# Taking layer 1's row maxima off the scores on VectorE in 33 of 48 steps, and the switch's key sums on GpSimd

## The diff under test

In layer 1, 33 of a slot's 48 steps no longer add the maxima in the bank: VectorE adds the negated maximum to the scores on their way from the bank to `P`, and ScalarE takes the exponential there in place. For this a product with one column of the maxima, repeated 128 times, puts them on all 128 partitions of bank 5, and ScalarE copies them as `shifts` (float32) and one row of them to `lifts`. The other 15 steps (`LIFTED`) keep the addition by a product, which now contracts over 128 rows, all but two of them zero. The sum of the switch's keys over the experts goes from one VectorE reduction to four GpSimd additions, and one reduction of the switch is cut in two. `eyes` of layer 3 and a comparison buffer share space with other tiles.

```diff
+LIFTED = (0, 1, 2, 30, 31, 32, 33, 40, 41, 42, 43, 44, 45, 46, 47)
+
+def on_vector(s, k):
+    return layer(s) == 1 and k not in LIFTED
...
             def ffn(p):                                  # GpSimd
-                for which in (0, 2):
+                for which in range(3):
+                    total = sk if which == 1 else sq
...
-                        pool.tensor_tensor(sq, sq, gated[0][:, 512 * e:512 * (e + 1)], ALU.add
+                        pool.tensor_tensor(total, gated[1][:, 0:512] if (which, e) == (1, 1) else total,
+                                           gated[which % 2][:, 512 * e:512 * (e + 1)], ALU.add
                                            ).then_inc(*did("expert_sum", p, which, e))
...
             def shift_T(t, g):                           # TensorE
+                if layer(t) == 1:
+                    dst = unit(7, "first_shift", t) if (t, g) == (B, 0) else bank[5]
+                    for n in range(4):
+                        mm = pe.matmul(dst[:, n * T:(n + 1) * T],
+                                       MZ[:, 2 * g + n // 2, n % 2, 1 + n % 2:2 + n % 2].to_broadcast([T, 128]),
+                                       identb[0:T, 0:T], start=True, stop=True, skip_group_check=True)
...
             def scores(s, g, c):                         # TensorE
-                if c == 0:
+                lifted = l == 1 and not on_vector(s, t)
+                if c == 0 and l != 1 or lifted and (c == 0 or on_vector(s, t - 1)):
                     pe.wait_ge(*seen("shift", s, g))
                 if (s, t) >= (0, 2):
-                    pe.wait_ge(*seen("exp", s - (t < 2), (t - 2) % STEPS // CT, (t - 2) % CT))
+                    last, k = s - (t < 2), (t - 2) % STEPS
+                    pe.wait_ge(*seen("shifted" if on_vector(last, k) else "exp", last, k // CT, k % CT))
...
                 if l == 1:
-                    pe.matmul(ps[0:CW, 0:GW], ctxT[s % 2][:, cols], qt[s % 2][:, g * GW:(g + 1) * GW], start=True, stop=False)
-                    mm = pe.matmul(ps[0:CW, 0:GW], lift[STACK:ROWS, int(c == CT - 1), :], lifts[STACK:ROWS, g % 2, :],
-                                   start=False, stop=True)
+                    mm = pe.matmul(ps[0:CW, 0:GW], ctxT[s % 2][:, cols], qt[s % 2][:, g * GW:(g + 1) * GW], start=True, stop=not lifted)
+                    if lifted:
+                        mm = pe.matmul(ps[0:CW, 0:GW], lift[:, int(c == CT - 1), :], lifts[:, g % 2, :], start=False, stop=True)
...
             def exps(s, g, c):                           # ScalarE
+                if on_vector(s, g * CT + c):
+                    act.wait_ge(*seen("shifted", s, g, c))
+                    act.activation(P[0:CW, n, :], P[0:CW, n, :], ACT.Exp).then_inc(*did("exp", s, g, c))
+                    return
...
             def shift(t, g):                             # ScalarE
                 if layer(t) == 1:
-                    dst = lifts[STACK:ROWS, g % 2, :]
...
+                    act.activation(shifts[:, g % 2, :], bank[5][:, 0:GW], ACT.Copy).then_inc(*did("shift", t, g))
+                    act.activation(lifts[STACK:STACK + 1, g % 2, :], bank[5][STACK:STACK + 1, 0:GW], ACT.Copy
+                                   ).then_inc(*did("shift", t, g))
+                    return
...
             def switch(p):                               # VectorE
-                    if which == 1:
-                        dve.wait_ge(*empty("sw", p, n - 1))
-                        V_.reduce_sum(sk, gated[1].rearrange("t (e n) -> t n e", e=SE), AX).then_inc(*did("keys_sum", p))
...
+            def subtract(s, g, c):                       # VectorE
+                dve.wait_ge(*seen("scores", s, g, c))
...
+                dst = P[0:CW, (g * CT + c) % P_SLOTS, :]
+                src = bank[c % 2][0:CW, 0:GW]
+                if c == CT - 1:
+                    V_.scalar_tensor_tensor(dst, src, pad_keys[:, 0:1], shifts[:, g % 2, :], ALU.add, ALU.add
+                                            ).then_inc(*did("shifted", s, g, c))
+                else:
+                    V_.tensor_tensor(dst, src, shifts[:, g % 2, :], ALU.add).then_inc(*did("shifted", s, g, c))
...
             for j in range(-2 * STEPS, (SLOTS + 2) * STEPS):
-                side.run(j)
                 s, k = divmod(j, STEPS)
                 g, c = divmod(k, CT)
+                if 0 <= s < SLOTS and on_vector(s, k):
+                    subtract(s, g, c)
+                side.run(j)
```

More of the change, by code:

```diff
@@ L36 @@
 ROWS = BIAS_ROW + 3
+PAD_ROW = 64
 NEG = -float(2 ** 30)
@@ L222, in build @@
         half_power = sb("half_power", [128, 16])
-        eyes = sb("eyes", [128, GH, T], BF16)
         gqk = sb("gqk", [128, 2, 128])
+        pad_keys = sb("pad_keys", [128, 1])
         lift = sb("lift", [128, 2, CW], BF16)
@@ L268, in build @@
         qtb = [qreg[:, i, 0:H * T] for i in (0, 1)]
+        shifts = sb("shifts", [128, 2, GW])
         lifts = sb("lifts", [128, 2, GW], BF16)
+        eyes = lifts[:, 0, :].rearrange("p (h n) -> p h n", h=GH)
         vreg = sb("vreg", [128, 2, CT * 168])
@@ L307, in build @@
         rank = sb("rank", [T, 80])
-        cmp_small = sb("cmp", [T, 2, 256])
+        cmp_small = {0: sb("cmp", [T, 2, 64])[:, :, :]}
+        cmp_small[3] = cmp_small[0]
+        cmp_small[2] = accP[0:T, :, 0:256]
         gated = [early[0:T, SQ * i:SQ * (i + 1)] for i in (0, 1)]
@@ L336, in build @@
         wide_ps, sums_ps = bank[5][:, 0:2 * T], bank[5][:, 2 * T:4 * T]
-        shift_small, shift_wide = (as_bf16[5][STACK:ROWS, c:c + GW] for c in (400, 0))
+        shift_small = as_bf16[5][STACK:ROWS, 400:400 + GW]
         def unit_ps(*key):
@@ L485, in _ @@
             sp.wait_ge(*seen("pool_setup"))
-            sp.dma_start(lift[STACK:STACK + 1, 1, :], a["padrow"][:, SP_ - CW:SP_]).then_inc(*did("const_in", by=16))
+            sp.dma_start(lift[PAD_ROW:PAD_ROW + 1, 1, :], a["padrow"][:, SP_ - CW:SP_]).then_inc(*did("const_in", by=16))
             side = Weave(lane(((0, key_stores()),)), lane(((0, key_loads()),)), lane(((0, contexts()),)), lane(((0, odd_context()),)),
@@ L496, in _ @@
             for ap, value in ((ones[:, :], 1.0), (half_power[:, :], -0.5), (KS[:, :, KN:], 0.0), (KS[STACK:ROWS, :, :], 1.0),
-                              (lift[STACK:ROWS, :, :], 1.0), (qreg[:, :, H * T:], 0.0), (qreg[STACK:ROWS, :, :], 1.0), (lift[STACK:STACK + 1, :, :], 0.0),
+                              (lift[:, :, :], 0.0), (lifts[:, :, :], 0.0), (lift[STACK:STACK + 1, :, :], 1.0), (lifts[PAD_ROW:PAD_ROW + 1, :, :], 1.0),
+                              (qreg[:, :, H * T:], 0.0), (qreg[STACK:ROWS, :, :], 1.0),
                               (MZ[:, :, :, :], 0.0), (V[0][:, :, H * VW:], 0.0), (V[1][:, :, H * VW:], 0.0), (acnt[:, :], 0.0), (MZ[:, :, :, 0:1], 1.0),
@@ L782, in transposed @@
                     ps = unit(at, "sT", p, which)
-                    pe.wait_ge(*(seen("expert_sum", p, 0, SE - 1) if which == 0 else seen("keys_sum", p)))
+                    pe.wait_ge(*seen("expert_sum", p, which, SE - 1))
                     for c in range(4):
@@ L885, in shift_T @@
                 pe.wait_ge(*seen("maxima", t, g))
-                dst = shift_wide if layer(t) == 1 and not (t == B and g == 0) else shift_small
+                if layer(t) == 1:
[4 more added lines that the diff above has]
+                                       identb[0:T, 0:T], start=True, stop=True, skip_group_check=True)
+                    mm.then_inc(*(filled("first_shift", t) if (t, g) == (B, 0) else did("shift_ps", t, g)))
+                    return
                 for n in range(4):
-                    mm = pe.transpose(dst[:, n * T:(n + 1) * T], MZ[:, 2 * g + n // 2, n % 2, :], identb[0:T, 0:T])
+                    mm = pe.transpose(shift_small[:, n * T:(n + 1) * T], MZ[:, 2 * g + n // 2, n % 2, :], identb[0:T, 0:T])
                 mm.then_inc(*did("shift_ps", t, g))
@@ L961, in wide_sums @@
                 pe.wait_ge(*seen("p_added", s, g, CT - 1))
+                if (s, g) != (2 * B - 1, GROUPS - 1):
+                    pe.wait_ge(*(seen("shift", s, g + 1) if g < GROUPS - 1 else seen("shift", s + 1, 0)))
                 for i in range(GH):
@@ L1171, in exps @@
             def exps(s, g, c):
+                n = (g * CT + c) % P_SLOTS
+                if on_vector(s, g * CT + c):
+                    act.wait_ge(*seen("shifted", s, g, c))
+                    act.activation(P[0:CW, n, :], P[0:CW, n, :], ACT.Exp).then_inc(*did("exp", s, g, c))
+                    return
                 act.wait_ge(*seen("scores", s, g, c))
@@ L1181, in exps @@
                         act.wait_ge(*seen("values", os, og, oc // 4))
-                n = (g * CT + c) % P_SLOTS
                 act.activation(P[0:CW, n, :], bank[c % 2][0:CW, 0:GW], ACT.Exp).then_inc(*did("exp", s, g, c))
             def shift(t, g):
+                if (t, g) == (B, 0):
+                    act.wait_ge(*full("first_shift", t))
```

(51 more changed lines are left out.)

## The computation

```python
# _L1_xattn_ref: 16 heads of 64 dims, x is [8, 100, 128], context [8, 1444, 128]
attn = jax.nn.softmax(scores, axis=-1)          # scores = q k^T * 64 ** -0.5
# _L1_ffn_ref: 8 heads, 5 experts of 64 dims, 3 chosen for each head
ms = _topk_mask(ss, K)
md = _topk_mask(sd, K)
attn = jax.nn.softmax(jnp.einsum('bhid,bhjd->bhij', q * scale, k), axis=-1)
```

## Where the time went without the edit

| | before |
|---|---|
| median of 3 runs | 2659.59 us (2659.38 to 2678.28) |
| the profiled execution's own time | 2651.99 us |
| its span | 2650.1 us |
| TensorE matmul busy | 2437.2 us, 92% |
| VectorE busy | 1729.3 us, 65% |
| ScalarE busy | 1174.0 us, 44% |
| GpSimd busy | 742.4 us, 28% |
| mean granted TensorE clock | 0.973 |

### One profiled run, no edit

How to read it: one execution, slowest core, us unless ns; L and a number is a source line. 1 busy time by engine, 2 the same in 40 slices (tenths; PEclk the granted TensorE clock), 3 DMA queues, 4 the chain that set the end, 5 groups by cost and what they waited for, 6 DMA issues and landing times.

```text
span 2650.1 us, 47098 instructions
## 1 busy us (share of the span) xinstructions
PE 2437.2 (92%) x17158; PEld 1433.3 (54%) x17158; DVE 1729.3 (65%) x4125; ACT 1174.0 (44%) x2530; POOL 742.4 (28%) x759
## 2 busy tenths in 40 slices
PE   3898988999999999999999998888889899999998
PEld 0456666664544444444444444456656566666666
DVE  0577777784455555555656556688888887777774
ACT  2576666553222222222222324466655555555552
POOL 3221111004445454545545553311111111111000
PEclk9899999999999999999999998899999999999997
DMA  2442222200001010101101030333222322222210
GB/s 79 121 135 66 63 64 67 69 24 30 24 21 44 20 44 20 44 21 44 40 24 52 13 103 26 98 108 90 74 72 64 90 73 74 74 74 74 62 36 3
DMA packets 55474, 154.08 MB, mean 58 GB/s; under 512 B 12700, under 2 KB 17764, under 8 KB 52684
## 3 DMA queue, kind: packets, MB, share of 16 engines
q1 hardware_dynamic: 55244, 151.06, 19.7%
HBM read 123.76 MB, written 27.06 MB: 57 GB/s over the span
## 4 chain that ended last, share of the span: by engine, by line
PE 73%; DVE 12%; issue 6%; ACT 4%; POOL 3%; DMA 1%; SPq 1%; DVEq 0%; ACTq 0%; POOLq 0%
PE bank L956 11%; PE bank L907 9%; PE bank L871 7%; PE bank L935 7%; PE bank L914 5%; DVE mxp L1616 4%; PE bank L769 4%; PE bank L760 4%; PE bank L803 4%; PE bank L908 4%; PE bank L869 3%; PE bank L659 2%; PE bank L632 2%; PE bank L912 2%; PE bank L944 2%
## 5 line engine op out<-in xcount | busy, mean ns | idle before, releaser
L1183 ACT ACTIVATE P<-bank 128x400 f32<-128x400 f32 x1536 | 759.5, 504 | 1371.3 <-PE bank L908 734.9
L1616 DVE TENSOR_REDUCE mxp<-bank 100x1 f32<-100x482 f32 x1152 | 745.8, 656 | 564.1 <-PE bank L869 383.4
L871 PE MATMUL bank<-KS,qreg 97*128 97x482 bf16 x1152 | 439.7, 382 | 81.0 <-DVE mxp L1616 55.6
L598 POOL TENSOR_TENSOR accP<-accP,P 128x400 f32<-128x400 f32 x352 | 364.6, 1036 | 481.6 <-ACT P L1183 480.9
L914 PE MATMUL bank<-qreg,KS 99*128 99x200 bf16 x2304 | 399.1, 255 | 3.5 <-ACT P L1183 1.7
L956 PE MATMUL bank<-P,vreg 128*128 128x400 f32 x768 | 344.1, 544 | 0.0
L1612 DVE CUSTOM_DVE_ANT_0 early<-bank,early 100x482 f32<-100x482 f32 x384 | 246.8, 656 | 104.7 <-PE bank L871 97.9
L914 PEld LDWEIGHTS bank<-qreg,KS 99*128 99x128 bf16 x2304 | 219.8, 101 | 167.2 <-issue 42.7
L935 PE MATMUL bank<-P,vreg 128*32 128x300 f32 (+1 forms) x4608 | 278.8, 351 | 3.3
L871 PEld LDWEIGHTS bank<-KS,qreg 97*128 97x128 bf16 x1152 | 117.6, 102 | 174.7 <-DVE mxp L1616 98.4
L504 POOL TENSOR_TENSOR rstd_S<-rstd_S,half_power 100x1 f32<-100x1 f32 x32 | 17.6, 549 | 690.0 <-DVE rstd_S L1248 689.8
(11 more groups left out here) (222 smaller groups left out, 3434.1 us busy)
## 6 DMA issues: line engine op xcount, KB each, us to landing
KS<-scratch_k SPq DMA_DIRECT2D x288, 90.4 KB
KS<-scratch_odd SPq DMA_DIRECT2D x288, 90.4 KB
ctxT<-in_ctxT SPq DMA_DIRECT2D x31, 768.0 KB, 4.5
scratch_k<-kpreg SPq DMA_DIRECT2D x12, 1084.5 KB, 4.8
scratch_odd<-kpreg SPq DMA_DIRECT2D x12, 1084.5 KB, 4.9
switch_w<-in_swq SPq DMA_DIRECT2D x8, 1280.0 KB, 5.6
switch_w<-in_swv SPq DMA_DIRECT2D x8, 1280.0 KB, 5.7
vreg<-in_ctxN SPq DMA_DIRECT2D x8, 768.0 KB, 4.2
```

What stands on the lines that cost most here:

```text
L598: pool.tensor_tensor(dst, dst, src, ALU.add).then_inc(*did("p_added", s, g, c))
L871: mm = pe.matmul(dst, qreg[0:BIAS_ROW + 1, t % 2, own], KS[0:BIAS_ROW + 1, h // 2, cols], start=True, stop=True)
L1183: act.activation(P[0:CW, n, :], bank[c % 2][0:CW, 0:GW], ACT.Exp).then_inc(*did("exp", s, g, c))
L1616: V_.reduce_max(mxp[:, GH * g + i, ch:ch + 1], src, AX).then_inc(*did("max_chunk", t, n))
```

## Expected

The prediction took TensorE to bound layer 1: 69 us from removed additions plus 7 us from the kept ones, 76 us at most, less about 20 us of waits, leaves 56 us: 2603 us, range 2578 to 2640 us.

## On the chip

New time over old: 0.9603, so faster.

| | before | after |
|---|---|---|
| median (lowest to highest) | 2664.04 us of 4 runs (2659.38 to 2678.28) | 2557.01 us of 4 runs (2553.71 to 2562.50) |
| profiled execution, its own time and its span | 2651.99 us, 2650.1 us | 2553.71 us, 2551.9 us |
| TensorE matmul busy | 2437.2 us | 2299.0 us |
| VectorE / GpSimd busy | 1729.3 / 742.4 us | 1829.3 / 785.0 us |
| mean granted TensorE clock | 0.973 | 0.973 |

The ratio of after to before is 0.9603, with a 95% interval of 0.9569 to 0.9636: 107 us less by the medians, about twice the 56 us forecast. The granted clock is the same, so it has no part in this.

A forecast was written before the change was run, and what follows sets the result against it.

The forecast's parts named there:

- 56 us forecast: Net gain forecast for the whole kernel: 76 us at most off TensorE's path, less about 20 us of waits.
- TensorE sets the pace there: In layer 1's eight slots of about 128 us, TensorE is busy 126.44 us, VectorE 72.91 and GpSimd 64.52.
- the addition of the maxima takes from its start at 902.20 to the next product's start at 902.46, that is 0.26 us: Layer 1, TensorE's queue: one addition costs 0.26 us start to start, not the 0.34 us of its own pipelined duration.
- 33 x 8 x 0.26 = 69 us: Layer 1, TensorE's queue: removing 33 of 48 additions in each of eight slots saves 69 us, all on the path.
- The 15 give back 15 x 8 x 0.06 = 7 us.: Layer 1: the 15 additions kept, on 128 rows, cost 0.20 us each like another bf16 product, saving 7 us.
- I give back 2 to 3 us a slot, about 20 us: Layer 1, where VectorE is already busy: TensorE waits for the two-deep score banks, losing about 20 us in all.
- The loads forecast for VectorE and GpSimd: Layer 1 slot: VectorE rises from 72.9 to 87 and GpSimd to about 70 of about 119 us; both fit on average.
- 76 us at most: Layer 1, TensorE's queue: upper limit of the gain, 69 us from removed additions and 7 us from the 15 kept.
- The key sum on GpSimd: Layer 1 slot: takes 4.6 us off VectorE and gives GpSimd 4 additions of 1.27 us.
- The rival outcome, about 2680 us: Layer 1: VectorE holds score banks, each of 33 steps loses 0.35 us; slower by over 1% had chance 0.09.

## Afterwards

### Why the prediction was half of the measured gain

The main cause of the gain: the product that added the maxima read 3 of TensorE's 128 rows, between products that read all of them, and this cost 0.47 us of TensorE's queue (time from the start of a product to the start of the next), not 0.26 us. In each of eight slots the change removes 33 of the 48 such products and lets the other 15 read 128 rows. Making all 48 read 128 rows, zeros in the rest, and changing nothing else in the kernel before, took it from 2665 to 2583 us (ratio 0.9698). With all the other edits of the change but every addition kept on full rows, so without any subtraction on VectorE, it took 2561.5 us; the same with 64 rows took 2654.9 us (ratio 0.9966). The changed kernel took 2557.0 us.

- **"TensorE sets the pace there"**, and "the addition of the maxima takes from its start at 902.20 to the next product's start at 902.46, that is 0.26 us". The first held. The second, the price of one addition, is the step that failed, and with it "33 x 8 x 0.26 = 69 us". The spacing was read for the product alone, though its neighbours' starts stood in the same timeline: the scores ahead of it held the queue 0.77 us and the context product behind it 0.78 us, and both take 0.67 us without it. The price was 0.27 + 0.10 + 0.10 = 0.47 us, and at that price the 33 removed from each of 8 slots are worth 33 x 8 x 0.47 = 124 us of the queue, not 69 us.
- **"The 15 give back 15 x 8 x 0.06 = 7 us."** This was the gain put to the 15 additions that stay and now read 128 rows. The same error. Such an addition costs 0.17 us and its neighbours keep their 0.67 us, 0.30 us less than the 3-row one: 15 x 8 x 0.30 = 36 us. By these prices the queue got about 160 us shorter, where the prediction had 76 us.
- **"I give back 2 to 3 us a slot, about 20 us"**, for waits on VectorE where it also has other duties. The direction was right, the size too small and the place another. By the prices above the queue got 20.0 us a slot shorter and the slot 13.0 us: 7.0 us a slot came back, 56 us in all. The waits that the profile names for TensorE in one slot rose from 1.6 to 5.6 us, which is 4.0 of the 7.0 us; the rest was not isolated, and the price is somewhat high for the 12 of 48 steps in which another product than the context product follows the addition. The prediction expected TensorE to wait for the score banks that the subtractions hold. None of the named 5.6 us is for a subtraction; 3.6 us are for VectorE's row maxima. Nor did it take the subtractions to bring such waits: with no maxima added or subtracted they were 5.3 us. That fits a shorter queue running into waits that were hidden, such as the 2.95 us behind the switch's 2.90 us reduction that showed once the kernel before had full rows. Against the kernel with no maxima the changed one is 4.65 us a slot longer; its 15 products account for 15 x 0.17 = 2.55 us, which leaves about 2.1 us for the 33 subtractions (worked out, on the assumption that the other waits stay as they are). The loads forecast for VectorE and GpSimd, 87 and 70 of about 119 us, came out at 85.2 and 69.4 of 115.1 us.
- **That removing 33 additions is the larger part, 69 of "76 us at most".** It pays by itself: with the 15 that stay on 64 rows the kernel took 2575.8 us (ratio 0.9675). But where all 48 additions already read 128 rows, moving 33 of them to VectorE pays almost nothing: 33 x 0.17 = 5.6 us a slot leave the queue, and the slot goes from 115.3 to 115.15 us. TensorE's named waits in a slot rise from 1.9 to 5.6 us instead, 3.6 of these for VectorE's maxima.
- **The key sum on GpSimd** was counted as room on VectorE and as no gain of its own. With it put back the kernel took 2565.85 us (ratio 0.9642, an interval that overlaps the change's), so that held.
- **The rival outcome, about 2680 us** by VectorE holding the score banks so long that each step with a subtraction loses 0.35 us, did not come: the 2.1 us above over 33 steps are 0.06 us each.

The two errors ran against each other: the removed work was undervalued by 84 us and what came back by 36 us, which leaves 48 of the 51 us by which the gain was missed. That the miss was no larger is owed to this partial cancelling. Full rows in the kernel before gave 3.0 us a slot less than with the change's other edits. Of these, 1.0 us are a longer wait for the maxima and 0.9 us a product of the shift whose weights have 3 columns before and 128 in the change; about 1 us a slot was not isolated.

### What to carry to other kernels

Price a product by the whole cycle with and without it: compare the start-to-start spacing of its neighbours with that of the same products elsewhere, and look whether their weight loads run ahead. A small product that reads few rows (here 3 or 64) between full-row products may be cheaper with its operands padded with zeros to all 128 rows; try that edit before moving the work to another engine. Once the queue is shorter, list what it now waits for, since two cures for one cost do not add up.

### What the runs showed of the hardware

A bf16 product of 400 columns held TensorE's queue 0.17 us with 128 rows and 0.27 us with 3 or with 64 rows, and with the fewer rows its neighbours on either side lost 0.10 us each. 3 and 64 rows cost the same. With them no weight load was pulled ahead across the product: the loads stand at the start of the product that uses them (902.19 and 902.46 us in the kernel before) and not 0.34 us earlier as with 128 rows (910.80 us for a product at 911.14 us in the kernel after).

Not every product short of 128 rows pays this. Elsewhere in the kernel before, a product on 97 rows stands once ahead of one on 128 rows and once ahead of one on 64:

```profile
252.96 0.37 PE L871 MATMUL bank<-KS,qreg 97*128 97x482 bf16 x1
252.97 1.07 PEld L760 LDWEIGHTS bank<-xnT_F,early 128*128 128x128 f32 x8
253.17 1.03 PE L760 MATMUL bank<-xnT_F,early 128*128 128x100 f32 x8
...
2050.90 0.37 PE L871 MATMUL bank<-KS,qreg 97*128 97x482 bf16 x1
2051.20 0.90 PEld L769 LDWEIGHTS bank<-qt_odd,hm 64*100 64x100 f32 x8 [0.28 <-issue]
2051.20 1.11 PE L769 MATMUL bank<-qt_odd,hm 64*100 64x128 f32 x8
```

and in the kernel after a product on 128 rows stands ahead of one on 64:

```profile
857.83 0.37 PE L887 MATMUL bank<-kpreg,qreg 128*128 128x482 bf16 x1
858.13 1.14 PE L723 MATMUL bank<-q_work,wide_w 64*128 64x100 f32 x16
```

Ahead of 128 rows the product on 97 holds the queue 0.21 us, and the next load runs 0.20 us early; ahead of 64 rows it holds the queue 0.30 us, and the load starts with its product. Products on more than 64 and fewer than 97 rows were not looked at. Which rows are read does not decide it either: the additions read rows 96 to 98 or 64 to 127, the first of the products of L723 reads rows 0 to 63, and the product ahead of it holds the queue 0.30 us (857.83 to 858.13) where it is 0.20 us elsewhere.

The Trainium skill, page "TensorEngine Tiling (Array Packing)", section "Key Properties", says that changing the tiling mode drains TensorE. The spacing of 0.77, 0.27 and 0.78 us against 0.67, 0.17 and 0.67 us agrees with that, if a product on 3 or 64 rows counts as another mode than one on 97 or 128; the trace shows the lost time and the late loads, not the mode itself. The page "TensorE: Matmul & The Clock Gate", section "Part 2: What happens when you issue a matmul", says that the row count does not matter for the time of a weight load. For the load alone the traces agree (0.09 us with 3 rows, 0.10 us with 128), but with 3 and 64 rows the load started only with its product.
